# Routing inside the attention of the next batch, gates normalized once, and one cast in four on VectorE

## The chip, the cores and the metric

The kernel runs on 1 core of one Trainium2 chip. The core has a matmul engine (TensorE, PE in the profile), a vector engine (VectorE, DVE), an engine for functions such as the exponential (ScalarE, ACT), a general engine (GpSimd, POOL) and a queue for transfers (SyncE, SP); they run their own instruction streams and meet at semaphores. The metric is device time in microseconds. Before the change it is 2101.02 us, the median of 3 runs (2096.55 to 2104.34).

## The reference

Eight batches of 512 tokens with 128 channels go through four blocks; each is added to its input, and each starts with a LayerNorm without scale or shift.

```python
x = x + attn_a(_layernorm(x), Wq, Wk, Wv, Wo)      # 16 heads of 64, 4 of keys and values, rotary, causal
x = x + ffn(_layernorm(x), Wg, bg, W1, b1, W2, b2) # 8 experts
x = x + attn_b(_layernorm(x), W_qkv, W_out)        # 16 heads of 64, own keys, no mask
x = x + ffn(_layernorm(x), Wg, bg, W1, b1, W2, b2) # the same weights

def ffn(x, Wg, bg, W1, b1, W2, b2):
    gates = softmax(x @ Wg + bg)
    _, top_idx = top_k(gates, 2)
    g = gates * one_hot(top_idx, 8).sum(axis=-2)
    g = g / maximum(sum(abs(g)), 1e-12)
    h = gelu(einsum('btd,edh->bteh', x, W1) + b1)   # exact gelu, 512 hidden
    eo = einsum('bteh,ehd->bted', h, W2) + b2
    return einsum('bte,bted->btd', g, eo)
```

## The kernel before

**Stages.** After the weights have been loaded and split, there are four phases: attention "a", experts 0, attention "b", experts 1. Each float32 operand of the large matmuls is a float16 high half plus a float16 low half, and a product is three matmuls.

**An attention** is a pipeline of steps. A step is a batch and a group of four heads (four steps a batch), and has 16 units: four heads by four chunks of 128 keys. The order in each engine is written out by hand in a table of 16 slots per step (`first_attention`, `second_attention`): slot u stands for unit u, and each word in it is a task. On PE, S makes the scores of a unit three ahead (`pe_scores`, L284 to L288), X mixes the values with the finished unit (`pe_mix`, L308 to L313), m.. makes the scores whose maxima are wanted (`pe_max_scores`, L249), P. and V. are projections of later steps, M. and Y. turn maxima and outputs round, W. is the output projection of the batch before (L330, in step 0), TX turns the normed x of the next batch round. On ACT, E is the exponential of a unit (`act_exp`): L400 writes it as float32, and L402 writes it again as float16 unless the chunk is in `cast_on_dve`; in attention b chunks 1 and 3 are, and there DVE's task R casts it (`dve_cast`, L530). POOL's R subtracts the two into the low half pl (`low_half`, L542), for which X waits. On DVE, m.. takes the maxima (`dve_max`, L603), D divides the output by its sum, L. or C. split or rotate queries and keys, LX normalizes the next batch (`dve_ln`, L496, four instructions xn), XL is its low half (L504), WA adds the output projection to x (L522), ST takes the statistics of the new x (L515). The queue SP places queries, keys and maxima.

**The experts phase** begins with `route_*`, which runs after the attention has ended, batch by batch. DVE normalizes x (L496), ACT and DVE split it, PE turns it round (L232) and makes the logits (L860 to L862); then DVE finds the best two experts in 13 small instructions, each waiting on the one before (L919 to L933). PE counts places with small matmuls (L867 to L875), DVE makes slots (L944 to L950), and POOL scatters the rows to DRAM in order of expert, eight indirect transfers a batch (L1045). Two buffers in `kt` hold the rows to be sent. ACT takes the exponential of the eight logits of each token, and DVE normalizes the gates, per batch (L955 to L964). After the eighth batch, `dve_blocks_table` makes the table of blocks, SP pads the end of each expert's region (`pad_regions`, L1058) and `blocks_sp` loads the first block of 256 rows (L1073) when the padding and all scatters have landed. 39 blocks go through the experts, come back by an indirect transfer (L1249), and `combine_dve` adds them to x.

## Time and profile before

| | us |
|---|---|
| median of 3 runs | 2101.02 |
| profiled execution: time, span | 2105.1, 2103.4 |
| attention a, one batch (from 168.84) | 83.61 |
| attention a, last output projection ends | 748.1 |
| routing after it, and table and padding | 748.1 to 858.44 |
| blocks and return | 858.44 to 1017 |
| attention b, one batch (from 1254.56) | 98.70 |
| routing after it, and table and padding | 1840.6 to 1949.28 |
| blocks and return, output | 1949.28 to 2103.4 |

The span is the time from the first to the last instruction of one execution, on the one core; the run's own time is 1.7 us longer. Every time in the trace counts from the span's start. Busy time is that in which an engine carries out instructions; the list of waits says how long an engine stood still, and for which instruction of which engine. PEld is the loading of weights, which goes on beside PE's matmuls. L with a number is a line of the kernel before.

### The profile page before, as it was taken

The numbers are of one execution on the slowest core, as the hardware profiler recorded it, in microseconds if no ns is written. First come the engines' busy times: TensorE is split into PE (matmuls) and PEld (weight loads), VectorE is DVE, ScalarE is ACT, GpSimd is POOL, SyncE is SP. The second block draws the span as 40 slices with busy tenths as digits, with TensorE's granted clock in tenths as the row PEclk, the third lists the DMA queues.
The fourth block names the chain that finished last, engine by engine and source line by source line (L and its number), as shares of the span: only waits on it lengthen the run. The fifth ranks groups of instructions, "written<-read, shape, count | busy, mean of one in ns | idle before, by whom it ended". The sixth has DMA issues, their size and how long they took to land.

```text
span 2103.4 us, 57711 instructions
## 1 busy us (share of the span) xinstructions
PE 1700.5 (81%) x20832; PEld 1216.6 (58%) x20832; DVE 1625.8 (77%) x3848; ACT 1327.6 (63%) x2904; POOL 1404.1 (67%) x1436
## 2 busy tenths in 40 slices
PE   0899999999999931596399999999999999811793
PEld 0467767677677621495156666666666666610793
DVE  5787787877877657487699889797979797576686
ACT  3586776767767810495178677677778677510793
POOL 1586777767877837376088677787878787656473
PEclk9999999999999965798699999999999999955897
DMA  5212121212221112333232222232222222023235
GB/s 217 58 48 50 43 54 44 54 43 50 48 54 44 36 59 91 85 96 107 72 76 71 58 67 66 65 73 62 66 62 69 63 72 64 11 80 102 77 94 151
DMA packets 172480, 147.43 MB, mean 70 GB/s; under 512 B 23920, under 2 KB 165488, under 8 KB 171696
## 3 DMA queue, kind: packets, MB, share of 16 engines
q1 hardware_dynamic: 163120, 125.11, 23.4%
q0 software_dynamic: 9088, 18.70, 2.9%
q8 instruction: 170, 2.79, 0.6%
q14 instruction: 102, 0.84, 0.1%
HBM read 30.12 MB, written 23.15 MB: 25 GB/s over the span
## 4 chain that ended last, share of the span: by engine, by line
PE 64%; DVE 18%; POOL 5%; issue 5%; DMA 4%; ACT 3%; SPq 2%; DVEq 0%; POOLq 0%; ACTq 0%
PE mx L249 7%; PE st L284 7%; PE st L285 6%; PE pj L330 6%; DVE maxes L603 4%; PE pv L308 4%; PE pv L311 4%; PE pv L313 4%; PE pv L1136 3%; PE pj L207 3%; PE pj L209 3%; PE pj L208 3%; PE tr L321 2%; DVE xn L496 2%; POOL slots_in L1045 2%
## 5 line engine op out<-in xcount | busy, mean ns | idle before, releaser
L542 POOL TENSOR_TENSOR pl<-pf,ph 128x512 f16<-128x512 f32 (+3 forms) x1024 | 994.7, 993 | 393.8 <-ACT ph L402 287.9
L400 ACT ACTIVATE pf<-st 128x512 f32<-128x512 f32 (+3 forms) x1024 | 532.1, 520 | 187.0 <-PE st L288 106.4
L603 DVE TENSOR_REDUCE maxes<-mx 128x1 f16<-128x512 f32 (+3 forms) x1024 | 574.7, 585 | 92.8 <-PE mx L252 56.7
L308 PE MATMUL pv<-vb,ph 128*128 128x66 f16 x3328 | 408.0, 193 | 5.8 <-POOL pl L542 4.3
L311 PE MATMUL pv<-vb,ph 128*128 128x64 f16 x3328 | 407.9, 194 | 0.0
L313 PE MATMUL pv<-vb,pl 128*128 128x66 f16 x3328 | 406.2, 192 | 0.0
L402 ACT ACTIVATE ph<-st 128x512 f16<-128x512 f32 (+3 forms) x768 | 379.9, 495 | 0.0
L308 PEld LDWEIGHTS pv<-vb,ph 128*128 128x128 f16 x3328 | 312.7, 97 | 104.6 <-POOL pl L542 28.3
L249 PE MATMUL mx<-kt,turned 128*128 128x512 f16 (+3 forms) x1024 | 343.4, 343 | 27.3 <-DVE maxes L603 22.5
L284 PE MATMUL st<-turned,kt 128*128 128x512 f16 (+3 forms) x1024 | 347.6, 339 | 3.0 <-ACT ph L402 2.2
L285 PE MATMUL st<-turned,kt 65*128 65x512 f16 (+3 forms) x1024 | 349.8, 342 | 0.0
L311 PEld LDWEIGHTS pv<-vb,ph 128*128 128x128 f16 x3328 | 309.0, 97 | 61.6
L313 PEld LDWEIGHTS pv<-vb,pl 128*128 128x128 f16 x3328 | 310.4, 98 | 0.0
L1249 POOL DMA_INDIRECT returned<-ob,to x156 | 166.3, 1066 | 103.2 <-issue 52.6
L1045 POOL DMA_INDIRECT slots_in<-kt,slot x128 | 125.9, 984 | 104.2 <-DVE slot L950 65.2
L249 PEld LDWEIGHTS mx<-kt,turned 128*128 128x128 f16 x1024 | 100.1, 98 | 115.8 <-DVE maxes L603 65.1
L232 PE MATMUL tr<-ident,xn 128*128 128x128 f16 x256 | 27.1, 270 | 159.5 <-DVE xn L504 158.8
L530 DVE CAST ph<-pf 128x512 f16<-128x512 f32 x256 | 146.5, 572 | 8.4 <-ACT pf L400 6.3
L662 POOL TENSOR_TENSOR el<-rope,eh 128x512 f16<-128x512 f32 (+1 forms) x96 | 110.9, 1155 | 39.6 <-ACT eh L423 39.3
L285 PEld LDWEIGHTS st<-turned,kt 65*128 65x128 f16 x1024 | 99.6, 97 | 34.5
L554 DVE TENSOR_TENSOR y<-pv,rs 128x256 f32<-128x256 f32 x256 | 108.7, 425 | 9.0 <-DVE rs L552 0.2
L426 ACT ACTIVATE eh<-pj 128x512 f16<-128x512 f32 x128 | 76.4, 597 | 62.1 <-PE pj L209 56.0
(194 smaller groups left out, 3811.2 us busy)
## 6 DMA issues: line engine op xcount, KB each, us to landing
turned<-eh SPq DMA_DIRECT2D x256, 128.0 KB, 2.4
kt<-eh SPq DMA_DIRECT2D x320, 64.0 KB, 2.0
turned<-el SPq DMA_DIRECT2D x256, 64.0 KB, 2.1
kt<-el SPq DMA_DIRECT2D x160, 64.0 KB, 2.0
xb<-slots_in SPq DMA_DIRECT2D x78, 129.0 KB
kt<-xn SPq DMA_DIRECT2D x32, 256.0 KB
yt<-returned SPq DMA_DIRECT2D x32, 256.0 KB, 4.3
returned<-ob,to POOLq DMA_INDIRECT x156
```

Of the source, the lines that this page charges most:

```text
L249: last = pe.matmul(m.mx[:, k % 2, 0:keys], m.qt[par][:, h, qt * P:(qt + 1) * P], m.kt[par][:, 0, hk, 0:keys], start=True, stop=not a.causa ...
L284: pe.matmul(out, m.kt[par][:, 0, hk, keys], m.qt[par][:, h, q0:T], start=True, stop=False, skip_group_check=True)
L285: last = pe.matmul(out, m.kt[par][0:HD + 1, 1, hk, keys], m.tt[par][0:HD + 1, h, q0:T], start=False, stop=not a.causal, skip_group_check=True)
L308: pe.matmul(m.pv[:, h % 2, qt, :], m.ph[:, r, q], v[:, kc, hv, 0:VW], start=first, stop=False, skip_group_check=True)
L311: pe.matmul(m.pv[:, h % 2, qt, 0:HD], m.ph[:, r, q], v[:, kc, hv, VW:VW + HD], start=False, stop=False, skip_group_check=True)
L313: last = pe.matmul(m.pv[:, h % 2, qt, :], m.pl[:, r, q], v[:, kc, hv, 0:VW], start=False, stop=(kc == NT - 1), skip_group_check=True)
L400: last = act.activation(m.pf[:, r, q0:T], m.st[:, u % 2, q0:T], ACT.Exp, scale=HD ** -0.5)
L402: last = act.activation(m.ph[:, r, q0:T], m.st[:, u % 2, q0:T], ACT.Exp, scale=HD ** -0.5)
L542: eng.tensor_tensor(m.pl[:, r, q0:T], m.pf[:, r, q0:T], m.ph[:, r, q0:T], ALU.subtract)\
L603: dve.tensor_reduce(m.maxes[:, h // 2, qt, h % 2:h % 2 + 1], m.mx[:, k % 2, 0:(qt + 1) * P if a.causal else T], AX.X, ALU.max).then_inc(s. ...
L1045: pool.indirect_dma_start(out=s.slots_in[:, :], out_offset=bass.IndirectOffsetOnAxis(ap=m.slot[:, r, k, t:t + 1], axis=0), in_=m.send[:, r ...
L1249: pool.indirect_dma_start(out=m.returned[:, :], out_offset=bass.IndirectOffsetOnAxis(ap=m.to[:, block % HOMES, k:k + 1], axis=0), in_=m.ob ...
```

## The change

Routing is no longer a stage. The routing of batch b is cut into tasks with names that begin with r, which stand in the attention's tables and are active while the attention works on batch b + 1: rS (statistics) and rN (norm) in step 0, rH (high half, on ACT), rL (low half, on POOL), rT (turning, on PE), rK, rG (logits, on PE), rA and rB in step 1, rC, rD, rP (places, on PE), rE and rF (slots) in step 2. The eight scatters of the batch stand on POOL as rV (step 2), rX (step 3) and rY (step 0 of the batch after). The last batch is routed after the attention's end, and so are the scatters that are then left. The inverse root of the variance is a power on POOL (rR) instead of a square root on ACT and a reciprocal on DVE. Normed rows for routing have their own place (`m.xr`, in the table memory of the rotary), one buffer `m.send` instead of two, and SP copies the finished rows into its second half (`route_rows`). Logits, marks and maxima of all batches are kept, and the gates are normalized once, in one chain behind the table (`gates_dve`). All matmuls of the routing go to the bank `tr`, which the attention uses for turning; `wait_turning_bank` has each user of that bank wait for the reader of the user before. In attention b, `cast_on_dve` is (1,) instead of (1, 3): for chunk 3 ACT takes the exponential twice and DVE casts nothing. The tables of both attentions are written anew, and other tasks stand in other slots too.

```diff
-    pool = "|".join(["R"] * UNITS)
-    return Attention("b", False, False, GROUP, 4, 2, pe, act, dve, pool, (), (1, 3), ())
+    pool = "R rX rY|rL R|R|R|R|R|R|R rX|R|R rY rY|rV R|R|R|R rR|R|rX R rV"
+    return Attention("b", False, False, GROUP, 4, 2, pe, act, dve, pool, (), (1,), ())
...
+def wait_turning_bank(pe, a, s, st, task):
+    here = turned_in(a, st)
+    at = here.index(task)
+    if at:
+        x, before = st, here[at - 1]
...
+    wait(pe, reader, count)
...
+            elif task in ("rT", "rG", "rP") and main and st.b and st.g == (2 if task == "rP" else 1):
+                wait_turning_bank(pe, a, s, st, task)
...
+def route_turn(pe, m, s, b):
+    wait(pe, s.r.low, s.routed + b + 1)
+    for part in range(2):
+            last = pe.transpose(m.tr16[:, (part * NT + t) * P:(part * NT + t + 1) * P],
+                                m.send[:, t, 0, part * D:(part + 1) * D], m.ident16[:, :])
+    last.then_inc(s.r.turned, 1)
...
+def route_high(act, m, s, b):
+    wait(act, s.r.normed, s.routed + b + 1)
...
+    act.activation(m.send[:, :, 0, 0:D], m.xr[:, :, :], ACT.Copy).then_inc(s.r.high, 1)
...
+def route_scale(pool, m, s, b):
...
+    pool.tensor_tensor(m.rstd[:, tiles], m.var[:, tiles], m.power[:, :], ALU.pow).then_inc(s.r.scaled, 1)
...
+def route_low(pool, m, s, b):
+    wait(pool, s.r.high, s.routed + b + 1)
+    pool.tensor_tensor(m.send[:, :, 0, D:2 * D], m.xr[:, :, :], m.send[:, :, 0, 0:D], ALU.subtract)\
...
+def route_send(pool, m, s, g, b, i):
+    t, k = divmod(i, TOP)
+    if i == 0:
+        wait(pool, s.r.homes, s.routed + b + 1)
+        wait(pool, s.r.slots, s.routed + b + 1)
+        wait(pool, s.r.row_kept, 16 * (s.routed + b + 1))
...
+    elif task == "rN":
+        wait(dve, r.scaled, nth)
...
+        wait(dve, r.low, nth - 1)
+        wait(dve, r.scattered, sent_upto(s, b))
...
+            last = dve.tensor_scalar(m.xr[:, t, :], m.x[:, n * D:(n + 1) * D], m.mean[:, n:n + 1], m.rstd[:, n:n + 1],
+                                     ALU.subtract, ALU.mult)
...
+    elif task == "rK":
+        wait(dve, r.turned, nth)
...
+    elif task == "rE":
+        wait(dve, r.placed, nth)
...
+    gate, total = m.logit[:, :, :], m.gate_sum[:, :]
+    dve.tensor_tensor(gate, gate, over(m.best[:, 0, :]), ALU.subtract).then_inc(s.gate_logit, 1)
+    wait(dve, s.r.exped, s.turn + 1)
+    link(dve.tensor_reduce(total, gate, AX.X, ALU.add))
...
+    def ends(last):
+        for i in range(NT * TOP - sum(slot.count("rY") for slot in a.pool), NT * TOP):
+            route_send(pool, m, s, g, B - 2, i)
+        route_scale(pool, m, s, B - 1)
+        route_low(pool, m, s, B - 1)
+        for i in range(NT * TOP):
+            route_send(pool, m, s, g, B - 1, i)
```

The order on DVE in attention b, around the boundary of steps 0 and 1 of a batch. maxes are the maxima of the next step, ph the cast, el a low half of queries or keys, xn the normed x for the next batch's attention, rope (in the second fence) the normed x for the routing. Before, the stretch around xn:

```order
L554 TENSOR_TENSOR y<-pv,rs 128x4x64
L530 CAST ph<-pf 128x512
L603 TENSOR_REDUCE maxes<-mx 128x1 x3
L530 CAST ph<-pf 128x512
L496 TENSOR_SCALAR xn<-x,mean,rstd 128x128 x4
L603 TENSOR_REDUCE maxes<-mx 128x1
L552 RECIPROCAL rs<-pv 128x4
L554 TENSOR_TENSOR y<-pv,rs 128x4x64
L582 SCALAR_TENSOR_TENSOR el<-pj,eh 128x512
```

After, from the end of step 0 into step 1:

```order
L588 CAST ph<-pf 128x512
L640 SCALAR_TENSOR_TENSOR el<-pj,eh 128x512
L1022 TENSOR_SCALAR send<-first_home 128x2x4
L1026 TENSOR_SCALAR rope<-x,mean,rstd 128x128 x4
L610 RECIPROCAL rs<-pv 128x4
L612 TENSOR_TENSOR y<-pv,rs 128x4x64
L661 TENSOR_REDUCE maxes<-mx 128x1
L648 SCALAR_TENSOR_TENSOR vb<-pj,vb 128x8x64
L661 TENSOR_REDUCE maxes<-mx 128x1 x2
L554 TENSOR_SCALAR xn<-x,mean,rstd 128x128 x4
L661 TENSOR_REDUCE maxes<-mx 128x1
```

xn has moved from slot 10 to slot 1 of step 1, and the four routing instructions of the same kind (L1026) stand at the end of the step before, behind that step's last maximum.

The order on POOL in attention b, from its last batch to its end. pl is a low half of the exponentials, slots_in the scatter, returned the way back from the experts. Before:

```order
L685 MEMSET kt 1x2x2048
L542 TENSOR_TENSOR pl<-pf,ph 128x512 x512
L1045 DMA slots_in<-kt,slot 35072x258 x16
```

After, from the last scatter of step 2 of the last batch:

```order
L967 DMA slots_in<-send,slot 35072x258
L600 TENSOR_TENSOR pl<-pf,ph 128x512
L967 DMA slots_in<-send,slot 35072x258
L600 TENSOR_TENSOR pl<-pf,ph 128x512 x7
L967 DMA slots_in<-send,slot 35072x258
L600 TENSOR_TENSOR pl<-pf,ph 128x512 x5
L967 DMA slots_in<-send,slot 35072x258 x4
L946 TENSOR_TENSOR rstd<-var,power 128x4
L951 TENSOR_TENSOR send<-rope,send 128x4x128
L967 DMA slots_in<-send,slot 35072x258 x8
L1358 DMA returned<-ob,to 9216x128 x78
```

All 64 scatters of a phase stood behind the last low half before; now two stand between the low halves of the last step, four follow the last of them, and the eight of the last batch stand behind its power and its low half.

## Rows read from the trace of the kernel before

**Rows 1.** Page, busy time, share of the span and instructions of each engine.
```profile
PE 1700.5 (81%) x20832; PEld 1216.6 (58%) x20832; DVE 1625.8 (77%) x3848; ACT 1327.6 (63%) x2904; POOL 1404.1 (67%) x1436
```

**Rows 2.** Stretches: length; busy us (count) of PE, PEld, DVE, ACT, POOL; clock; DMA.
```profile
168.84:252.45 83.61, 79.80 (x1045) 58.78 (x1045) 67.58 (x147) 61.81 (x163) 63.03 (x76) 1.00 0.20 49
...
748.10:842.00 93.90, 15.14 (x224) 11.68 (x224) 70.61 (x336) 8.48 (x18) 56.41 (x57) 0.51 0.27 85
...
1254.56:1353.26 98.70, 96.83 (x1193) 63.78 (x1193) 84.60 (x164) 73.36 (x138) 74.63 (x65) 1.00 0.27 66
```

**Rows 3.** Waits of PE: first attention, six batches, 168.84 to 675.92; sum, times, longest.
```profile
PE mx L249 <- DVE maxes L603: 9.7, 15, 1.3
...
PE mx L249 <- DMA turned<-el: 4.3, 5, 1.6
```

**Rows 4.** Waits of PE: second attention, six batches, 1155.85 to 1748.06.
```profile
PE mx L249 <- DVE maxes L603: 6.8, 6, 1.1
```

**Rows 5.** Timeline after the first attention: start, length, instruction, [idle before].
```profile
748.10 0.69 DVE L522 TENSOR_TENSOR x<-pj,x 128x512 f32<-128x512 f32 x1 [9.38 <-PE pj L330]
...
751.79 1.12 DVE L496 TENSOR_SCALAR xn<-x,mean,rstd 128x128 f32<-128x128 f32 x4
...
753.60 0.69 DVE L504 TENSOR_TENSOR xn<-xn 128x512 f16<-128x512 f32 x1 [0.69 <-ACT xn L441]
...
754.35 1.03 PE L232 MATMUL tr<-ident,xn 128*128 128x128 f16 x8 [6.29 <-DVE xn L504]
...
756.17 0.19 PE L860 MATMUL pj<-wg,xt 128*128 128x8 f16 x1 [0.79 <-DVE xt L509]
...
756.48 0.17 PE L862 MATMUL pj<-wg,xt 128*128 128x8 f16 x1
...
759.37 0.19 DVE L933 TENSOR_TENSOR choice<-one 128x32 f16<-128x32 f32 x1
```

**Rows 6.** Timeline, queue of SP, up to the first block load.
```profile
858.44 3.86 SPq L1073 DMA_DIRECT2D xb<-slots_in  x4
```

**Rows 7.** The same after the second attention: x, and the first block load.
```profile
1840.63 0.69 DVE L522 TENSOR_TENSOR x<-pj,x 128x512 f32<-128x512 f32 x1 [12.67 <-PE pj L330]
...
1949.28 2.77 SPq L1073 DMA_DIRECT2D xb<-slots_in  x3
```

**Rows 8.** Timeline, last batch of the first routing and its table.
```profile
837.58 0.19 DVE L933 TENSOR_TENSOR choice<-one 128x32 f16<-128x32 f32 x1
...
839.44 0.18 DVE L950 CAST slot<-slot_f 128x8 uint32<-128x8 f32 x1
...
841.79 0.35 DVE L993 CAST ends<-free 128x8 int32<-128x8 f32 x1
```

**Rows 9.** Group by shape on POOL, whole span: count, busy us, mean ns.
```profile
L662 POOL TENSOR_TENSOR el<-rope,eh 128x512 f16<-128x512 f32 x64 | 74.0, 1156 | 13.0 <-ACT eh L423 12.8
```

**Rows 10.** Tile slots_in: the scatters, ns min/median/max.
```profile
L1045 POOL DMA_INDIRECT slots_in<-kt,slot x128: 952/958/1355, 763.3 to 1942.1; - x128
...
  issue: 39.0, 118
```

**Rows 11.** Groups by shape on DVE, second attention, six batches; busy us, mean ns.
```profile
L530 DVE CAST ph<-pf 128x512 f16<-128x512 f32 x192 | 106.7, 556 | 1.7
...
L496 DVE TENSOR_SCALAR xn<-x,mean,rstd 128x128 f32<-128x128 f32 x24 | 16.8, 759 | 0.0
```

**Rows 12.** Group by shape on ACT, second attention, one batch: count, busy us, mean ns.
```profile
L402 ACT ACTIVATE ph<-st 128x512 f16<-128x512 f32 x32 | 19.2, 599 | 0.0
```

**Rows 13.** One unit of the second attention: PE, then POOL, then PE.
```profile
1300.22 0.38 PE L284 MATMUL st<-turned,kt 128*128 128x512 f16 x1
...
1299.67 4.69 POOL L542 TENSOR_TENSOR pl<-pf,ph 128x512 f16<-128x512 f32 x4 [1.15 <-DVE ph L530]
...
1305.48 0.19 PE L308 MATMUL pv<-vb,ph 128*128 128x66 f16 x1
```

**Rows 14.** Timeline of POOL, last step of the second attention.
```profile
1803.30 11.92 POOL L542 TENSOR_TENSOR pl<-pf,ph 128x512 f16<-128x512 f32 x10 [0.36 <-DVE ph L530]
```

More of the change, by code:

```diff
@@ L663, in pool_split_low, with pool_step @@
         .then_inc(s.split_low, 1)
-def pool_step(pool, m, a, s, st, main=True, prep=True, queries=True):
+def pool_step(pool, m, a, s, g, st, main=True, prep=True, queries=True):
     n, n2 = st.next(), st.next().next()
+    sends, order = {"rV": 2, "rX": 3, "rY": 0}, [x for slot in a.pool for x in slot]
+    sent = {"rV": 0, "rX": order.count("rV"), "rY": order.count("rV") + order.count("rX")}
     for u in range(UNITS):
@@ L1522, in _ @@
             pool.memset(m.ones[:, :], 1.0)
+            pool.memset(m.power[:, :], -0.5)
             pool.memset(m.before[:, :], 1.0)
```

447 lines of the change are left out of this document (248 added, 199 removed).

## The prediction, written before the changed kernel was timed

> **What bounds the kernel now.** I read the busy line first [rows 1]: TensorE (PE) leads with 81% of the span. The reader should not take that as one limit, because it is an average over stages, so the table of stretches comes next [rows 2]. In a batch of the first attention PE is busy 79.80 of 83.61 us, and in a batch of the second 96.83 of 98.70 us, at a granted clock of 1.00: there PE is the bound, and what is added to its stream is paid nearly in full. In the routing stage that follows the first attention, PE is busy 15.14 of 93.90 us at a granted clock of 0.51, VectorE (DVE) 70.61 and GpSimd (POOL) 56.41: this is a serial chain of small DVE instructions, and nothing large stands beside it. The list of PE's waits then says what little PE idles for in the attentions: mostly the maxima that DVE takes, 9.7 us over six batches of the first attention and 6.8 us over six of the second [rows 3, 4], and in the first also the transfer that places queries, 4.3 us [rows 3]. The longest of these waits, 1.3 and 1.1 us, come once a batch in the timeline, behind the four xn instructions of the next batch's LayerNorm (task LX).
>
> **The two routing stages go, a tail stays.** In the first, the attention's last addition to x starts at 748.10 [rows 5] and the first block is loaded at 858.44 [rows 6]: 110.3 us. In the second it is 1840.63 to 1949.28 [rows 7], 108.7 us. Seven of the eight batches now route inside the attention. What stays is the last batch, worked out from the same chain with t = 0 at the addition:
> - In before, the choice of the first routed batch ends at 759.56 (759.37 + 0.19) [rows 5], t = 11.5. The square root on ScalarE (ACT) and the reciprocal become one addition on DVE and one power on POOL of four values per partition. The trace has no power. Its cost lies between nothing and a whole low half on POOL, 1.16 us [rows 9], less what it replaces, which is about 0.5; I take it as even, since four columns are nearer to nothing. The low half itself moves from DVE, 0.69 us [rows 5], to POOL, 1.16 us [rows 9]: +0.5. Choice at t = 12.0.
> - From the end of a choice to the end of its slots the last batch took 837.77 to 839.62 = 1.85 us [rows 8]. Slots at t = 13.8.
> - The table follows directly. From its first cast to the first block load it was 841.79 to 858.44 = 16.65 us [rows 8, 6], most of it the eight transfers that pad the regions, and their landing. First load at t = 30.5.
> - Beside these 16.65 us run eight scatters at 0.96 + 39.0/118 = 1.29 us each [rows 10], so they are issued by t = 24.1 and have 6.4 us to land. The gates, now one chain for all batches, also lie there: the old chain took 2.2 us a batch (839.62 to 841.79) [rows 8]; with eight times the columns at about 1 ns each (the cast of 512 columns takes 556 ns [rows 11]) I estimate 5 us behind a table of 5 us, ready by t = 24. If that cover were gone, the later of the two would be late by what it exceeds 30.5.
>
> So the stages shrink by 110.3 - 30.5 = 79.8 and 108.7 - 30.5 = 78.2, together **158.0 us**. PE's clock costs nothing new here: these terms are already read at 0.51.
>
> **What seven routed batches add in each attention.** On PE: eight transposes, 1.03 us at clock 0.51 [rows 5], so about 0.55 at 1.00; twelve logit matmuls, 756.17 to 756.65 = 0.48 [rows 5]; eight small matmuls for the places, which I price like the logits, 8/12 of 0.48 = 0.3. Sum 1.3 us a batch, on the path.
>
> On DVE: some 27 small instructions at 0.22 us, one copy of 0.7 and four xr instructions that are the twins of xn. A twin costs 0.759 us inside the attention [rows 11], four 3.0. That is about 10 us. In the first attention DVE goes from 67.6 to 78 of 84 us; in the second from 84.6 by +10 and by -16 x 0.556 = -8.9 [rows 11] (one cast of each head goes) to 86 of 99. ACT gets 16 exponentials of 0.599 [rows 12]: 73.4 + 9.6 + 0.6 = 84. POOL gets 8 x 1.29 + 1.16 + the power = 12: 63.0 to 75, and 74.6 to 87 [rows 2]. No engine passes PE. The exchange of cast against exponential is therefore priced at nothing, as is the DVE chain in short pieces; if the cover goes, each costs its excess over PE's length, not its own length.
>
> The four xr are priced apart, because xn shows what such a block does: DVE is held for 3 us, its maxima are late, and PE waits. The bounds are 0 (they stand behind the last maximum of a step, where in the second attention no maximum is due for two slots) and 9.7/6 = 1.6 or 6.8/6 = 1.1 us a batch [rows 3, 4]. I take 1.0 in both, nearer to the row that shows the same instruction. In the first attention, low half L1 and projection P4 move one slot forward and m00 one slot back, so the wait for placed queries, 4.3/6 = 0.7 us a batch [rows 3], goes; what is late next is the maxima, already priced. First attention: 1.3 + 1.0 - 0.7 = 1.6, seven times 11.2. Second: 2.3, seven times 16.1. Together **+27.3 us**. Bounds: all idle of PE gone (3.8 and 1.9 us a batch, rows 2) gives 1.3 - 3.8 and 1.3 - 1.9, seven times -22; nothing of the scatters hidden gives 10.3 us more a batch, +144.
>
> Are the scatters hidden? Behind a waiting scatter stand the low halves, and for these PE's mixing matmuls wait. One unit shows the room [rows 13]: its scores start at 1300.22, its low half is the third of four that fill 1299.67 to 1304.36 and ends at about 1303.2, and the mixing starts at 1305.48. The room is 2.3 us, one scatter takes 1.29, and POOL gains it back since it is idle 12 us of a batch. Two in a row (rY rY, once in each routed batch) need 2.6 and pass it by 0.3, 4 us over 14 batches, which I leave to the range. Hence zero.
>
> **The last batch** of an attention has no next batch's maxima, and POOL is the bound at its end: ten low halves in 11.92 us [rows 14], without a gap. Scatters there are on the path. In the second attention two stand in the last step ahead of its last low half and one in the crowded half step before: 3 x 1.29 = 3.9. In the first POOL has gaps and I count one, 1.3. Together **+5.2 us**. The four sends behind the last low half lie beside the output projection.
>
> **Sum.** The profiled execution took 2105.1 us (span 2103.4 and 1.7 around it). 2105.1 - 158.0 + 27.3 + 5.2 = 1979.6. The median of the runs, 2101.0, is 4.1 below the profiled one; 1979.6 - 4.1 = **1975.5 us**.
>
> **A rule that speaks against it.** Four xn take 1.12 us, 0.28 each, after the attention, where POOL does nothing [rows 5], and 0.759 each inside it [rows 11]: DVE and POOL stand in each other's way. The Trainium skill, SBUF — State Buffer, "A bandwidth-pool intuition that's wrong (but worth ruling out)", tells of an exclusive lock between the two that also keeps POOL from writing a DMA's descriptors, and gives 3.1 us for such a DMA beside a DVE copy instead of 0.62. By that figure each scatter would pass the 2.3 us of room by 0.8, 112 scatters by 90 us, and the time would be about 2065, which lies in case 1 below. The trace agrees that one waits for the other, but its slowest scatter took 1.355 us [rows 10], and the sum goes by its rows.
>
> **Rivals.**
> 1. *The scatters are not hidden.* If each is held up by the four xr or xn in a row (up to 3.0 us), a scatter takes up to 1.29 + 3.0 = 4.3 and exceeds the room by 2.0. For half of them (56) that is 112 us, for one in four 56. For it: four in a row do take 3.0 us inside the attention. Against: the slowest of 128 scatters took 1.355 us [rows 10], though with four xn beside them in each batch of the routing. I take the one in four: about 2031.
> 2. *The new order also fills PE's gaps.* With more S ahead of the maxima, PE's idle goes: -22 instead of +27.3, about 1926 to 1945. For: single waits make up nearly all of PE's idle. Against: DVE is fuller.
> 3. *Slower: POOL becomes the bound.* The place is the sends in steps 0, 2 and 3 of each routed batch. The change loses if the loops lose 158.0 - 5.2 = 153 us, 10.9 a batch. POOL's room is 2.3 us ahead of PE, so eight scatters must take 2.3 + 10.9/8 = 3.7 us each, from where the change is slower. At 4.3 us each it would be 8 x 2.0 = 16 a batch, 224 in all: 1975.5 - 27 + 18 + 224 = about 2190. Against: nearly three times the slowest measured.
> 4. *The change doesn't remove the stage:* if the padding or the rest of the scatters end later than counted, the tail grows from 30.5 towards 40, +19 us for both: 1995. This lies in the range.
>
> **How the numbers follow.** Forecast with case 4: 0.66 (1950 to 2005). Case 1: 0.18 (2005 to 2090). Case 2: 0.12 (below 1950). Case 3: 0.04. The range 1940 to 2025 leaves out the end of case 2, the upper half of case 1 and case 3, some two in ten. 0.5% of 2101 is 10.5 us, about what can be told from no change. Faster by over that needs less than 2090.5: 0.94. Same: 0.02. Slower: 0.04.
>
> **What would show it.** Right: the stretch from the attention's last x addition to the first block load is about 30 us in both; a batch is about 85 and 101 us; DMA_INDIRECT inside the attention keeps a median below 1.1 us; PE's waits on POOL's pl stay under 1 us a batch; waits of mx on maxes grow by about 1 us. Wrong: batches over 88 or 105 us, with PE waiting on pl behind a scatter (case 1) or POOL busy throughout (case 3), or a first block load that waits for scatters or gates rather than for the padding.

## The result, and the profile after

The changed kernel took 2081.15 us (median of 5 runs, 2080.18 to 2086.74), the kernel before 2102.84 us beside it (2096.55 to 2104.34). The ratio is 0.9914, 95% interval 0.9893 to 0.9934: faster by 0.9%. The forecast was 1975.5 us with a range from 1940 to 2025. The direction was right, the size was not: 22 us were gained instead of 125, and the time lies well outside the range.

The first view to read is the page's busy time, engine by engine, as in [rows 1].

```profile
PE 1729.5 (83%) x20832; PEld 1231.3 (59%) x20832; DVE 1630.5 (78%) x3616; ACT 1384.2 (67%) x3012; POOL 1419.5 (68%) x1469
```

DVE has 232 fewer instructions than before and is busy for 5 us longer. Removing instructions did not remove time: those that are left take longer. The next view is the table of stretches, with the columns of [rows 2]: one batch of the first attention and two of the second.

```profile
365.48:459.17 93.69, 82.16 (x1074) 59.83 (x1073) 78.63 (x180) 63.63 (x162) 73.05 (x86) 1.00 0.21 52
1368.57:1474.60 106.03, 98.40 (x1221) 64.74 (x1220) 92.06 (x180) 80.87 (x154) 82.88 (x74) 1.00 0.28 69
1582.67:1691.10 108.43, 101.10 (x1221) 66.25 (x1220) 91.82 (x180) 81.15 (x154) 83.02 (x74) 0.97 0.27 67
```

A batch of the first attention went from 83.61 to 93.69 us [rows 2], while PE's busy time rose by 2.4 us only. PE now stands idle 11.5 us of a batch instead of 3.8. In the second attention the batch went from 98.70 to 106.03 us in the first of the two shown, and idle time of PE from 1.9 to 7.6.

The two rows of the second attention differ by 2.4 us in a column that is easily passed over, the granted clock: 1.00 against 0.97. PE's waits are alike in both, 7.3 and 7.1 us. In both PE works 1.5 us out of 4 and stands still for 2.32 us on end, until maxima are ready. In one batch the clock then stays at 1.00; in the other it is 0.50 from 1598 to 1602, and the same matmul takes 0.61 instead of 0.39 us:

```profile
1383.65 0.39 PE L274 MATMUL mx<-kt,turned 128*128 128x512 f16 x1 [2.32 <-DVE maxes L661]
...
1597.75 0.61 PE L274 MATMUL mx<-kt,turned 128*128 128x512 f16 x1 [2.32 <-DVE maxes L661]
```

Only one of the six batches of the second attention ran at 1.00 throughout; the others had 0.95 to 0.98 and took 106.8 to 109.0 us. Before the change all six had 1.00. So of the 9.1 us that a batch of the second attention grew, some 1.8 us (the mean of 107.8 less 106.0) go with the clock. In the first attention four of six batches had 0.96, but their lengths do not part from the other two (93.9 to 95.7 against 93.7 and 94.4). Why the clock fell after one of two equal waits and not after the other stays open.

The tails came as forecast. In the timeline (start, length, instruction) these rows answer to [rows 5, 6, 7]: the last addition to x of the first attention, the power on POOL that the home rows wait for, the choice, the slots, and on the queue of SP the first block's load, then the same load after the second attention.

```profile
820.07 0.69 DVE L580 TENSOR_TENSOR x<-pj,x 128x512 f32<-128x512 f32 x1 [12.76 <-PE pj L378]
...
823.85 0.17 DVE L1022 TENSOR_SCALAR send<-first_home 128x8 f32<-128x8 f32 x1 [1.16 <-POOL rstd L946]
...
832.15 0.19 DVE L1062 TENSOR_TENSOR choice<-rope,one 128x32 f16<-128x32 f32 x1
...
834.07 0.17 DVE L1080 CAST slot<-slot_f 128x8 uint32<-128x8 f32 x1
...
850.08 0.41 SPq L1182 DMA_DIRECT2D send<-slots_in  x1
...
1925.10 0.40 SPq L1182 DMA_DIRECT2D send<-slots_in  x1
```

From 820.07 to 850.08 it is 30.0 us, and from 1895.47, the last addition of the second attention, to 1925.10 it is 29.6. The sum said 30.5 for both.

The span can now be laid out by these additions (the changed kernel's first and ninth stand at 176.18 and 1152.75). All in us, before and after:

| part | before | after | difference |
|---|---|---|---|
| first attention, six batches | 507.1 | 567.1 | +60.0 |
| its last batch | 64.9 | 76.8 | +11.9 |
| to the first block load | 110.3 | 30.0 | -80.3 |
| second attention, six batches | 592.2 | 646.9 | +54.7 |
| its last batch | 84.0 | 95.8 | +11.8 |
| to the first block load | 108.6 | 29.6 | -79.0 |
| all else | 636.2 | 632.9 | -3.3 |
| span | 2103.4 | 2079.1 | -24.3 |

The stages gave 159.3 us (forecast 158.0). The fourteen batches that hold a routing took back 138.4 us, where the forecast had 27.3 + 5.2 = 32.5. The whole error is in that line: 9 to 12 us a batch instead of about 2.

What does PE wait for there? This is its list of waits (sum, times, longest) over five batches of the first attention, and then over six of the second, beside [rows 3, 4]. The first list adds up to 53 us, the second to 41; the largest entries are shown.

```profile
PE mx L274 <- DVE maxes L661: 22.5, 17, 1.8
PE st L332 <- DMA turned<-rows: 9.2, 10, 1.6
PE tr L921 <- DVE choice L1062: 7.5, 5, 1.5
PE pj L247 <- DVE rope L634: 5.8, 8, 0.9
...
PE mx L274 <- DVE maxes L661: 16.9, 10, 2.3
PE pj L232 <- DVE el L640: 11.2, 6, 1.9
PE pv L356 <- POOL pl L600: 8.8, 18, 0.6
```

The wait for the placed queries is all but gone (0.5 us), as forecast. But the waits for maxima grew from 9.7 us in six batches to 22.5 in five, and new waits stand beside them. Three quarters of the time in either list ends with a DVE instruction: DVE is late, though it is busy for 84% of a batch of the first attention and 87% of one of the second. Why it is late can be read from the groups by shape (count, busy us, mean ns), four batches of the first attention and then five of the second:

```profile
L554 DVE TENSOR_SCALAR xn<-x,mean,rstd 128x128 f32<-128x128 f32 x16 | 15.1, 1003 | 0.0
L1011 DVE SCALAR_TENSOR_TENSOR half<-half 128x4 f32<-128x4 f32 x4 | 4.3, 1077 | 0.1
L1014 DVE SCALAR_TENSOR_TENSOR var<-var,half 128x4 f32<-128x4 f32 x4 | 3.2, 792 | 0.1
L1062 DVE TENSOR_TENSOR choice<-rope,one 128x32 f16<-128x32 f32 x4 | 3.6, 898 | 0.0
...
L588 DVE CAST ph<-pf 128x512 f16<-128x512 f32 x80 | 67.6, 845 | 7.2 <-ACT pf L458 7.2
L1026 DVE TENSOR_SCALAR rope<-x,mean,rstd 128x128 f32<-128x128 f32 x20 | 14.4, 778 | 0.0
L1007 DVE TENSOR_TENSOR half<-bn 128x4 f32<-128x4 f32 x5 | 5.8, 1155 | 0.0
L1047 DVE TENSOR_TENSOR t<-t,best 128x32 f32<-128x32 f32 x5 | 5.4, 1080 | 0.2
```

Instructions on four columns take about 1 us here; the very same ones after the attention take a fifth to a seventh of that, 0.16 us for L1011 and for L1014 in the timeline of the last batch, with POOL idle. In the attention the statistics of a batch lie so, DVE first, then the matmul of PE that waits for the maximum behind them, and then what POOL does meanwhile:

```profile
368.93 0.57 DVE L1007 TENSOR_TENSOR half<-bn 128x4 f32<-128x4 f32 x1
...
369.49 0.39 DVE L1009 TENSOR_TENSOR mean<-bn 128x4 f32<-128x4 f32 x1
369.91 1.08 DVE L1011 SCALAR_TENSOR_TENSOR half<-half 128x4 f32<-128x4 f32 x1
370.92 0.16 DVE L1012 TENSOR_SCALAR mean<-mean 128x4 f32<-128x4 f32 x1
371.11 0.80 DVE L1014 SCALAR_TENSOR_TENSOR var<-var,half 128x4 f32<-128x4 f32 x1
372.02 0.42 DVE L661 TENSOR_REDUCE maxes<-mx 128x1 f16<-128x256 f32 x1
...
372.49 0.39 PE L274 MATMUL mx<-kt,turned 128*128 128x512 f16 x1 [1.82 <-DVE maxes L661]
...
368.80 0.67 POOL L600 TENSOR_TENSOR pl<-pf,ph 128x256 f16<-128x256 f32 x1
369.43 0.43 POOL L600 TENSOR_TENSOR pl<-pf,ph 128x128 f16<-128x128 f32 x1
369.82 1.15 POOL L600 TENSOR_TENSOR pl<-pf,ph 128x512 f16<-128x512 f32 x1
370.98 0.91 POOL L600 TENSOR_TENSOR pl<-pf,ph 128x384 f16<-128x384 f32 x1
372.19 1.04 POOL L946 TENSOR_TENSOR rstd<-var,power 128x4 f32<-128x4 f32 x1 [0.30 <-DVE var L1016]
```

POOL works through four low halves without a gap. Add start and length: they end at 369.47, 369.86, 370.97 and 371.89. The four long ones of DVE's instructions (L1007, L1009, L1011, L1014) end at 369.50, 369.88, 370.99 and 371.91, each 0.02 to 0.03 us behind the end of a low half. These four last until the POOL instruction beside them is done. The block of seven instructions takes from 368.93 to 372.11, about 3.2 us instead of about 1, and the maximum behind it comes so late that PE stands still for 1.82 us. In the list of the first attention no wait for maxima is longer. So the theory to be tested: routing inside costs 9 to 12 us a batch because its instructions on DVE, and DVE's casts beside them, are drawn out by POOL's work and come late, and PE with them. The rivals: the new order itself, the number and chain of the instructions, the scatters, the exchange of a cast for an exponential, and POOL being late by itself.

### The profile page after: what moved, and what is told of

It reads as the page before. It is cut to its first block, busy times and chain, and to the rows that moved or that the text cites. A ratio compares the mean times of both kernels' runs of the same rounds, so it can differ in the third digit from the quotient of the medians.

```text
span 2079.1 us, 57278 instructions
## 1 busy us (share of the span) xinstructions
PE 1729.5 (83%) x20832; PEld 1231.3 (59%) x20832; DVE 1630.5 (78%) x3616; ACT 1384.2 (67%) x3012; POOL 1419.5 (68%) x1469
## 4 chain that ended last, share of the span: by engine, by line
PE 49%; DVE 26%; POOL 12%; issue 6%; DMA 3%; SPq 2%; ACT 2%; DVEq 0%; POOLq 0%; ACTq 0%
DVE maxes L661 7%; POOL pl L600 6%; PE pj L378 6%; PE mx L274 5%; PE st L332 5%; PE st L333 5%; PE pv L356 3%; POOL slots_in L967 3%; PE pv L1245 3%; PE pv L359 3%; PE pv L361 3%; PE pj L232 2%; DVE ph L588 2%; PE pj L234 2%; PE pj L233 2%
## 5 line engine op out<-in xcount | busy, mean ns | idle before, releaser
L600 POOL TENSOR_TENSOR pl<-pf,ph 128x512 f16<-128x512 f32 (+3 forms) x1024 | 981.0, 980 | 347.8 <-ACT ph L460 202.7
L661 DVE TENSOR_REDUCE maxes<-mx 128x1 f16<-128x512 f32 (+3 forms) x1024 | 574.2, 584 | 81.9 <-PE mx L277 57.5
L460 ACT ACTIVATE ph<-st 128x512 f16<-128x512 f32 (+3 forms) x896 | 455.6, 508 | 0.0
L356 PE MATMUL pv<-vb,ph 128*128 128x66 f16 x3328 | 414.7, 194 | 23.9 <-POOL pl L600 21.3
L356 PEld LDWEIGHTS pv<-vb,ph 128*128 128x128 f16 x3328 | 315.0, 98 | 141.2 <-POOL pl L600 68.4
L332 PE MATMUL st<-turned,kt 128*128 128x512 f16 (+3 forms) x1024 | 354.2, 346 | 12.3 <-DMA turned<-rows 10.8
L333 PE MATMUL st<-turned,kt 65*128 65x512 f16 (+3 forms) x1024 | 355.9, 348 | 0.0
L359 PEld LDWEIGHTS pv<-vb,ph 128*128 128x128 f16 x3328 | 313.0, 98 | 51.1 <-issue 3.0
L967 POOL DMA_INDIRECT slots_in<-send,slot x128 | 126.1, 985 | 56.6 <-issue 31.4
L332 PEld LDWEIGHTS st<-turned,kt 128*128 128x128 f16 x1024 | 100.1, 98 | 50.4 <-issue 10.0
L588 DVE CAST ph<-pf 128x512 f16<-128x512 f32 x128 | 106.3, 830 | 21.8 <-ACT pf L458 21.7
L612 DVE TENSOR_TENSOR y<-pv,rs 128x256 f32<-128x256 f32 x256 | 108.6, 424 | 8.7
L277 PE MATMUL mx<-mask_q,ident 128*128 128x128 f16 x512 | 114.4, 224 | 0.0
```

The lines of the kernel that those rows point to most:

```text
L332: pe.matmul(out, m.kt[par][:, 0, hk, keys], m.qt[par][:, h, q0:T], start=True, stop=False, skip_group_check=True)
L333: last = pe.matmul(out, m.kt[par][0:HD + 1, 1, hk, keys], m.tt[par][0:HD + 1, h, q0:T], start=False, stop=not a.causal, skip_group_check=True)
L356: pe.matmul(m.pv[:, h % 2, qt, :], m.ph[:, r, q], v[:, kc, hv, 0:VW], start=first, stop=False, skip_group_check=True)
L359: pe.matmul(m.pv[:, h % 2, qt, 0:HD], m.ph[:, r, q], v[:, kc, hv, VW:VW + HD], start=False, stop=False, skip_group_check=True)
L460: last = act.activation(m.ph[:, r, q0:T], m.st[:, u % 2, q0:T], ACT.Exp, scale=HD ** -0.5)
L600: eng.tensor_tensor(m.pl[:, r, q0:T], m.pf[:, r, q0:T], m.ph[:, r, q0:T], ALU.subtract)\
```

## The experiments

Batch lengths below are means over the six full batches of an attention, read between x additions of one profiled execution each. Comparisons are against the kernel before, on the same chips. In these sets of runs its median lay between 2099.5 and 2103.3 us, so a difference of under 4 us between two medians says little. The new kernel has 94.5 and 107.8 us a batch, the kernel before 84.5 and 98.7.

**Parts of the change alone.** First the new order without the routing in it, and with two casts in four (one of the lines; the others follow the changed tables with the r tasks left out).

```diff
-    pe = ("m00 S X V0|M1 m01 S m02 X|S X V1|S m03 TX X m10|S X Y0|m11 P0 S X|m12 S X P1 m13|Y1 S m20 X|"
+    pe = ("S M1 X|m00 V0 S m01 X|S X m02 V1 TX|m03 S X|m10 Y0 S m11 X P0|m12 S Y1 X m13|S X|S P1 X m20|"
```

> Routing stays a stage of its own, as before; only the other tasks of both attentions stand in the new order (with the waits for the turning bank that it needs), and chunks 1 and 3 are still cast on DVE. Theory A, the routing work itself is what lengthens a batch by 10 and 8 to 10 us: the batches stay at 84 and 99 us, and the time within 10 us of before, 2102. Theory B, the new order costs it (scores first in a slot, M0 and Y tasks moved, placed rows late): the batches come out at 88 and 103 or more, the time at 2150 or more.

2103.4 us, ratio 1.002 (1.0003 to 1.0037), batches of 83.6 and 99.9 us: theory A. Then the same with one cast in four.

```diff
-    pool, (), (1, 3), ())
+    pool, (), (1,), ())
```

> As the run with the order alone, and in the second attention chunk 3 is not cast on DVE but taken twice by ACT. Theory C, the exchange costs: the second attention's batch is 2 us or more longer than with the order alone, because ACT keeps each score bank longer. Theory A: no difference beyond 0.5 us a batch, since ACT goes from 73 to 83 of 99 us and DVE has less.

2069.35 us, ratio 0.9862 (0.9834 to 0.9891): faster than both kernels, and against both theories, of which one expected a loss and the other no difference. The batches are 83.1 and 95.6 us. In the second attention PE has nothing to wait for at all: its list of waits is empty, and the second of these stretches (columns as in [rows 2]) shows it busy throughout.

```profile
256.52:338.44 81.92, 79.38 (x1046) 59.31 (x1045) 67.37 (x147) 62.19 (x161) 62.91 (x76) 1.00 0.21 50
1342.20:1437.80 95.60, 95.60 (x1194) 64.38 (x1192) 77.14 (x147) 79.87 (x153) 73.00 (x64) 1.00 0.28 68
```

Four of the six batches of the first attention take 81.9 us, as the one shown; the third takes 87.95, which lifts the mean. The kernel before has such a third batch too (87.91), the changed kernel has none; its cause stays open. So the difference of the means below rather understates what the routing costs in the first attention.

So the order is not to blame; it carries the lighter DVE well. Against this kernel routing inside costs 94.5 - 83.1 = 11.4 and 107.8 - 95.6 = 12.2 us a batch. That eats the two stages, and 12 us more: the part of the change with the large diff loses, the small one wins.

The exchange in the old order, and the exchange undone in the changed kernel:

> The kernel before with one edit: in the second attention only chunk 1 is cast on DVE. With the new order this edit gave 4.3 us a batch. If what it takes away is the wait of DVE and POOL for each other, it does not hang on the order: the batch falls from 98.7 to about 94.5 to 95.5, the total to 2068 to 2075. If the gain needs the new order: less than 1.5 us a batch, total above 2090.

2100.1 us, ratio 0.9999 (0.9987 to 1.0012), batches of 84.2 and 99.0 us. Nothing, while e1 against e2 shows 99.9 - 95.6 = 4.3 us a batch. In the last batch, where no maxima of a next batch are due, the exchange takes off 6 us in either order (84.0 to 78.2, and 84.5 to 78.5, in the profiled executions), but in the six full ones the gain belongs to neither edit alone. The waits of PE over the second attention (1200 to 1700 us, some five batches) show a part of the reason: in the old order they are for maxima, in the new one with two casts for POOL, and the exchange removes only the latter.

```profile
PE mx L249 <- DVE maxes L603: 9.1, 5, 1.8
```

(old order, one cast in four) and

```profile
PE pv L328 <- POOL pl L558: 9.0, 20, 0.6
```

(new order, two casts in four: POOL's low half waits for the cast). Of the 4.3 us a batch 2.4 were idle time of PE; the other 1.9 went out of its busy time (97.6 to 95.6), and why is open.

> The changed kernel with chunk 3 cast on DVE again (1, 3). Theory A (DVE is what is late): the second attention gets slower, by 3 to 6 us a batch, total about 2105 to 2125. Theory C (ACT's second exponential is what is late): faster, about 2060. The first attention does not change in either.

2113.5 us, ratio 1.0073 (1.0045 to 1.0101); the second attention's batches are 112.2 instead of 107.8 us. The exchange that the prediction priced at nothing is worth 32 us in the changed kernel, 4.4 a batch and 3.4 in the last one. This is as theory A had it.

> The changed kernel with the tables of before, into which the routing tasks are put (xr right behind the last maximum, the places two slots later than in the change, so that PE need not wait for the choice), and cast (1,). Theory B, that the new order and the routing tasks go badly together in the first attention: a batch there falls from 94 to 88 to 90 and the total to about 2040. Theory A or D: 93 to 96 and 106 to 109, total 2070 to 2100.

This one has before's tables with the r tasks set into them, some in other slots than in the change. 2153.12 us, ratio 1.0239 (1.022 to 1.0259), batches of 97.1 and 115.6: slower than either theory had it. The new order, with its places for the r tasks, is worth 72 us once the routing is inside.

**Taking suspects out.** All leave work out, so their times are prices and no offers: the statistics and the choice of batches 1 to 6 (e4), the scatters of batches 0 to 6 (e5), three of four xr (e6), and all of these (e9). The first of the six batches still holds the full routing of batch 0 in e4, e6 and e9, so the price of a batch is a little more than the mean shows. In e5 and e9 the experts work on rows of zeros, so of these two the batches are the part to compare.

```diff
+    if 0 < b < B - 1 and task in ("rS", "rB", "rC"):
+        dve.sem_inc(r.linked, LINKED[task])
+        return
```

```diff
-                route_send(pool, m, s, g, st.b - 1 - (task == "rY"), sent[task])
```

```diff
-        for t in range(NT):
+        for t in range(NT if b in (0, B - 1) else 1):
```

> The changed kernel, but for batches 1 to 6 of each attention DVE leaves out the seven instructions of the statistics and the eleven that find the two experts (the marks of batch 0 are used again, so the output differs); turning, logits, xr, places, slots and all scatters stay. 18 of 33 small DVE instructions go. Theory A in the form that small DVE instructions with two SBUF operands each wait for a POOL instruction of up to 1.1 us and make the maxima late: the batches fall by 3 to 5 us each, total about 2030 to 2045. If the scatters or xr are the cause: by less than 1.5 us a batch, total above 2060.

> The changed kernel without the scatters of batches 0 to 6; the experts then work on rows of zeros, so the output and the stages after each attention are not to be compared, only the length of a batch in each attention (94 and 108 us in the changed kernel). Theory A (DVE instructions late): below 1.5 us a batch less in the first attention. Theory D, the scatters on POOL hold up the low halves and with them scores and exponentials: 4 us or more less in a batch of either attention.

> The changed kernel, but in batches 1 to 6 only one of the four xr instructions is issued (three tiles of four keep the rows of batch 0). If the four in a row are what makes the maxima late (my 1.0 us a batch), a batch of each attention falls by about 0.7 to 1.5 us; theory D expects nothing beyond 0.3.

| left out | us | ratio | a batch, first / second |
|---|---|---|---|
| nothing | 2081.15 | 0.9914 (0.9893 to 0.9934) | 94.5 / 107.8 |
| small instructions (e4) | 2051.52 | 0.9775 (0.9748 to 0.9802) | 93.3 / 104.5 |
| scatters (e5) | 2045.38 | 0.9729 (0.9703 to 0.9754) | 92.0 / 106.0 |
| three xr of four (e6) | 2056.92 | 0.9784 (0.9756 to 0.9811) | 94.1 / 105.4 |
| all three (e9) | 1976.98 | 0.9404 (0.9384 to 0.9425) | 87.6 / 100.0 |

> The changed kernel, and batches 1 to 6 leave out all three suspects at once: the statistics and the choice (rS, rB, rC), three of four xr, and the scatters of batches 0 to 6 (the experts then work on zeros). Alone they gave 29.6, 24.2 and 35.8 us. Theory A: each cost stands by itself, so the three add up: about 90 us off, some 1991 us, batches of about 90 and 99 us, where the new order without routing has 81.9 and 95.6; the rest, 8 and 4 us, is then the two images of PE, the copy, the two halves, the row transfer, and waits in their chain. Theory B: they all relieve the same wait, and the second and third bring little: about 2030 us, batches of 92 and 103. Theory C: with all gone the batches fall to 84 and 98, and nothing is left to explain: about 1945.

None of the three single runs fell clearly to one of its theories. The small instructions gave 1.2 and 3.3 us a batch where 3 to 5 or under 1.5 had been expected, the scatters 2.5 and 1.8 (under 1.5, or 4 and more), the xr 0.4 and 2.4 (0.7 to 1.5, or 0.3). Part of this is the clock: between batches at 1.00, e4 has 103.1 and e6 104.6 us in the second attention against 106.0, so 2.9 and 1.5.

The three give 29.6 + 35.8 + 24.2 = 89.6 us one by one, and 104.2 together. This lies between theories A and C. They do not relieve the same wait. In a batch of the second attention they come to 7.5 one by one and 7.8 together, so each stands by itself; in the first it is 4.1 and 6.9, so there one cleared suspect helps the next. With all three gone the first attention is still 4.5 us a batch above e2, the second 4.4. In the first the wait for rows fell to 0.9 us, without anything of it having been touched (the list of e9 from 271 to 743 us).

```profile
PE mx L274 <- DVE maxes L661: 18.4, 15, 1.8
...
PE st L332 <- DMA turned<-rows: 0.9, 2, 0.7
```

The scatters themselves were never slow. In the changed kernel they took 954/983/1177 ns (minimum, median, maximum), against 952/958/1355 in [rows 10]. What one costs lies behind it. In the second attention DVE's busy time falls from 92 to 88 us a batch when they go, though DVE carries out the same 180 instructions. In the first it stays at 78.5, and what is won there comes otherwise, as the next experiment shows for one wait.

**Two waits of the list.** The queue of SP explains the wait for rows: in one batch the row of maxima is ready at 515.03 (ACT), but stands behind four transfers of queries, which wait for a low half on POOL (el).

```profile
515.63 1.16 POOL L725 TENSOR_TENSOR el<-rope,eh 128x512 f16<-128x512 f32 x1
...
516.82 0.61 SPq L779 DMA_DIRECT2D turned<-eh  x1
517.47 0.61 SPq L781 DMA_DIRECT2D turned<-el  x1
518.12 0.61 SPq L779 DMA_DIRECT2D turned<-eh  x1
518.77 0.60 SPq L781 DMA_DIRECT2D turned<-el  x1
519.42 0.62 SPq L797 DMA_DIRECT2D turned<-rows  x1
...
521.22 0.38 PE L332 MATMUL st<-turned,kt 128*128 128x512 f16 x1 [0.85 <-DMA turned<-rows]
```

```diff
+            sp_place_rows(sp, m, s, st, 1)          # ahead of the queries
             wait(sp, s.split_low, n.count(3, 3))
             sp_place_queries(sp, m, s, n, 1, 2)
-            sp_place_rows(sp, m, s, st, 1)
```

> The changed kernel with one order turned round on SP's queue, in the first attention alone: the row of maxima of the step (ready at 515.03 in the batch looked at) goes ahead of four transfers of queries, which wait for a low half on POOL until 516.79. Scores wait for this row twice a batch, 0.85 + 0.79 us. Theory A: these waits are paid in full and go: 8 x 1.6 = 13 us, about 2068 us, the first attention's batches at 92.3. Theory B: the queries, now 0.6 us later, or the maxima take their place, and nothing is gained: 2081 us, batches of 94.

2072.25 us, ratio 0.9857 (0.984 to 0.9873): 8.9 us below the changed kernel. The row's wait is gone from the list, and the batches are 93.1 instead of 94.5. So 1.4 of 1.6 us a batch were real, nearly as theory A had it. It is a plain gain to take with the change.

```diff
-    m22 W1 W2 W3 S rP X m23|S rG P3 X|            (PE)
+    m22 W1 W2 W3 S X m23|S rG P3 X rP|
-    m22 WA R rE LX ST|rF R|m23 C3 R|               (DVE)
+    m22 WA R LX ST|R rE|m23 C3 R rF|
```

> As the run with the row first, and in the first attention the small matmuls for the places (rP) and what follows on DVE (rE, rF) stand one slot later, so that PE doesn't wait 1.5 us a batch for the choice. Theory A: that wait is paid in full as well: 7 x 1.5 = 10 us below the run with the row first, about 2058 us, batches of about 91. Theory B: PE is held elsewhere in the batch by the same late DVE, so the wait only moves: as the run with the row first.

2075.38 us, ratio 0.9869 (0.9851 to 0.9887). No gain over the run before it, and in the first attention's profile a loss: 94.1 us a batch against 93.1. This is theory B. The wait for the choice left the list, and the others grew by as much: maxima 23.8 to 26.0, projections behind rope 5.2 to 8.7, POOL's low halves 3.2 to 4.8 us over five batches. This wait was a place where PE met a late DVE, not a cause.

**Is it the meeting of DVE and POOL?** Two twins test it. In both, POOL's low halves of the exponentials compute 8 columns instead of up to 512; all else is there, the mixing matmuls too. One is the changed kernel, the other e2, with the routing as a stage.

```diff
-    eng.tensor_tensor(m.pl[:, r, q0:T], m.pf[:, r, q0:T], m.ph[:, r, q0:T], ALU.subtract)
+    eng.tensor_tensor(m.pl[:, r, q0:q0 + 8], m.pf[:, r, q0:q0 + 8], m.ph[:, r, q0:q0 + 8], ALU.subtract)
```

> The changed kernel, and POOL's low halves of the exponentials (L600) compute 8 columns instead of up to 512 in both attentions; the mixing matmuls are all there. To be compared with its twin that routes in a stage. Theory A, DVE and POOL hold each other up: with POOL nearly empty the small instructions of the routing take 0.15 to 0.2 us in the attention, as in the tail, not 0.4 to 1.1, and the price of routing a batch inside falls from 12 us (94.0 against 81.9, and 108 against 95.6) to the work on PE, 3 to 4 us; the kernel is then some 100 us faster than its twin. Theory B, it is the number of instructions and the length of their chain: the price stays near 8 to 12 us a batch, and the kernel is within 40 us of its twin.

> The twin: the kernel before with the new order and one cast in four (2069.4 us), and the same low halves of 8 columns. Both theories: batches of the attentions at PE's own length, some 80 and 94 us, the two stages as before, so about 2040 us. Theory A: the twin that routes inside is some 100 us faster; theory B: by less than 40.

| | inside | stage | inside against stage, a batch |
|---|---|---|---|
| full low halves | 2081.15 us; 94.5 / 107.8 | 2069.35 us; 83.1 / 95.6 | +11.4 / +12.2 |
| low halves of 8 columns | 1924.97 us; 84.7 / 97.0 | 2032.06 us; 79.7 / 95.2 | +5.0 / +1.8 |

The ratios are 0.9151 (0.9125 to 0.9178) and 0.966 (0.9632 to 0.9688). POOL is busy for 36 us of a batch in the first attention of the inside twin and for 23 in the second, instead of 73 and 83. Then routing inside is 107 us faster than the stage; with POOL's full work it is 12 us slower. (The inside kernels also normalize the gates once; the last run below puts that at some 4 us.) The number of instructions and their chain are the same in both lines, so they are not what costs the greater part: in the first attention 6.4 of 11.4 us a batch hang on POOL's low halves, in the second 10.4 of 12.2.

The twins take away two things at once: what POOL does to DVE's instructions, and POOL's own work, which can itself be late. How much each is worth was not measured apart. The lists of the changed kernel put little on the latter: 2.0 of 53 us of waits in the first attention end with a low half pl, 8.8 of 41 in the second, and the wait for rows, 9.2 of the 53, stands behind a low half el in the batch shown above. And all twelve full batches of the inside twin ran at a clock of 1.00, so what the clock cost is in the difference too. The stage's twin gained 37 us from the emptier POOL, the changed kernel 156. Groups of the inside twin over the second attention, to be held against those of the changed kernel above:

```profile
L661 DVE TENSOR_REDUCE maxes<-mx 128x1 f16<-128x512 f32 x315 | 209.4, 686 | 19.5 <-PE mx L274 16.8 <-issue 0.3
L588 DVE CAST ph<-pf 128x512 f16<-128x512 f32 x79 | 33.0, 417 | 6.5 <-ACT pf L458 6.5
L1026 DVE TENSOR_SCALAR rope<-x,mean,rstd 128x128 f32<-128x128 f32 x20 | 5.5, 334 | 0.0
L1047 DVE TENSOR_TENSOR t<-t,best 128x32 f32<-128x32 f32 x5 | 1.0, 191 | 0.2
L1007 DVE TENSOR_TENSOR half<-bn 128x4 f32<-128x4 f32 x5 | 0.8, 152 | 0.0
```

The cast fell from 845 to 417 ns, the xr from 778 to 334, L1047 from 1080 to 191, L1007 from 1155 to 152. The maxima, which are read from PSUM, take what they took in the changed kernel (683 ns there in the batch from 1368.57 on). The Trainium skill, SBUF — State Buffer, "Who interferes with whom", has the same division: a DVE instruction with two inputs in SBUF contends with a POOL instruction that reads SBUF, copies, casts and tensor-scalar instructions can enter a two-port mode in which they contend with POOL as well, and a reduction never does. The rows agree in each of the five groups; that it is the port which made them long is argued from this and was not measured by itself.

What remains in the second attention, 1.8 us, is mostly PE's own work: PE is busy for 96.50 us of a batch in one twin and 95.23 in the other, 1.3 us as forecast. In the first, 5.0 us remain. PE's own work is 2.2 of them (80.92 against 78.72 us busy in whole batches); the rest is waits, half of them for rotated queries and keys (rope).

**A better version.** The third part of the change, gates normalized once, without the first: the routing remains a stage, in e2's order and casts.

```diff
-        wait(dve, s.exped, b + 1)
-        link(dve.tensor_reduce(m.t2[:, :], m.gate_exp[:, :, :], AX.X, ALU.add))
...
+    gates_dve(dve, m, s)
```

> The kernel before with the new order, one cast in four (as in the run that took 2069.4 us), and the gates normalized once for all batches behind the table; the routing stays a stage of its own. Theory A: the gate chain of 2.2 us is on the path of seven of eight batches of both stages, less the transposes of the next batch that run beside it (1.0 us): 14 x 1.2 = 17 to 14 x 2.2 = 31 us off, 2038 to 2053 us. Theory B: the stage's batch of 11.7 us is set by something that the chain stands beside (scatters of 7 us, the next batch's LayerNorm): about 2069 us, no change.

2064.88 us, ratio 0.9817 (0.9783 to 0.9851). This is the fastest kernel here that does all the work, but not clearly ahead of e2, as the intervals overlap. The stage shrank from 107.7 to 105.0 us only, where 8 to 15 had been expected of each. The time lies between the two theories. The chain of waits over 25 us of it says why, in shares of that stretch:

```profile
by line: POOL slots_in L1081 33.5%; issue 21.0%; DMA slots_in<-kt,slot 19.5%; PE tr L232 4.2%; DVE xt L525 2.8%; DVE xn L520 2.8%; DVE xn L512 2.7%; DVE t L945 1.6%; DVE rope L948 1.6%; DVE t L946 1.6%; DVE t L965 1.6%; DVE best L944 1.6%; 
```

With the gates gone the scatters, the pauses between them and their landing hold the stage for about three quarters of the time. The second theory was the better one.

## Why the prediction was wrong, step by step

- **The stages go, a tail stays: right.** 30.0 and 29.6 us against 30.5; choice at t = 12.3 against 12.0, slots at 14.2 against 13.8. The power on four values was taken as even with what it replaces, nearer to nothing than to a low half. It took 1.04 us, close to the other end, and yet the choice came only 0.3 us later than the sum had it.
- **What seven routed batches add: wrong, and this is the step that failed.** +27.3 us were forecast, and with the last batches +32.5; it was +138.4. The step is the sentence "No engine passes PE", by which DVE's chain, and POOL's, were priced at nothing beyond the four xr. Busy time below PE's is not the test. The busy times themselves came out near the forecast in the first attention: DVE 78.6 us (forecast 78), ACT 63.6, POOL 73.1 (75). Yet PE stood idle 11.5 us a batch there. What counts is when an instruction on which PE waits comes, and a block of 3.2 us on DVE made a maximum late and PE stand still for 1.8. e4, e5 and e6 each gave 24 to 36 us though no engine was full. Four terms in it:
  - "some 27 small instructions at 0.22 us", 5.9 us from rows of the routing stage. The 28 of them took 0.37 us on average in either attention, 10.3 and 10.5 us, and some 0.8 to 1.2. The rows had a warning which the prediction itself quoted under the rule that speaks against the change: xn took 0.28 us after the attention and 0.759 in it. It was applied to the four xr and to the scatters, and not to the small instructions and the casts.
  - Four xr at 0.759 us, 3 us, and 1.0 us a batch for the maxima behind them. In the first attention they took 0.38 us each, which by luck made up for a third of what the small ones had been put too low, and leaving three out gave 0.4 us. In the second they took 0.778 us each, as forecast, and leaving three out gave 2.4.
  - The casts of the second attention at 0.556 us. They took 0.845, and DVE came to 92 us instead of 86.
  - The clock of PE. The sum has it at 1.00 in the attentions, as before the change. It was 0.95 to 0.98 in five of six batches of the second, worth some 1.8 us a batch.
- **The exchange priced at nothing: wrong.** It is worth 4.3 us a full batch of the second attention, in the new order alone. In the old order the price of nothing would have held for these (e8).
- **PE's own work, 1.3 us a batch: too low in the first attention.** PE was busy 82.16 instead of 79.80 us, and the twins differ by 2.2. In the second it was 98.40 instead of 96.83, and the twins differ by 1.3, as forecast.
- **The scatters: right by their rows, wrong in effect.** None took over 1.18 us, and case 1 of the rivals, with scatters of 4.3 us, did not happen; that 2081 us lies in its band, and nearer to the 2065 of the rule that speaks against the change than to the sum, is luck. Yet leaving them out gives 36 us, 2.5 us a batch in the first attention, 1.8 in the second and 4.6 in the last batch of the second. The room of 2.3 us ahead of PE was the wrong measure, as it leaves out what else waits for POOL: DVE in the second attention, the row of maxima in the first.
- **The wait for placed queries goes: right in the list, but nothing was gained by it.** The wait for rows on the same queue took its place, 9.2 us over five batches.
- **Signs named in advance.** The bound set for "wrong", batches over 88 or 105 us, was passed, but not in the way named there: PE waits on POOL's low halves are 8.8 us over six batches of the second attention, 1.5 a batch, and those on maxima 22.5 over five and 16.9 over six. The rival that should have been on the list is the first one with DVE in place of the scatter: small instructions and casts that grow longer beside POOL, and maxima that come late behind them.

## What to carry to other kernels

Work that moves from a stage where one engine is alone into one where DVE and POOL both read SBUF has to be priced by rows from the destination, also for instructions of a few columns: take what the same instruction, or its nearest twin, takes there. A chain that waits for maxima has no use for DVE's average; look at the longest block between two of them. Compare the granted clock of batches as well: here PE's longer waits came with a lower clock in five of six batches of the second attention. When a change has three parts, run each alone: here the smallest one, one cast less beside a new order, gave more than the whole gain, and the largest took some of it back.

## What the runs showed of the hardware

- A subtraction of 8 columns on POOL took 208 ns (L600 in e13), the power of 4 columns 1041 ns in the same attention (L946).
- A DVE cast of 128x512 took 556 ns in the old order [rows 11], 660 in e2, 845 in the changed kernel and 417 in the twin with POOL busy for 23 us of a batch. POOL's share does not set this length alone: it was busy for 76% of a batch in the old order and in e2, and 78% in the changed kernel.
- DVE's reductions of 128x512 from PSUM stayed at 683 to 687 ns in all of them.
- PE stood still for 2.32 us in two batches alike. In one the granted clock stayed at 1.00, in the other it was at half, the lower level of 1.2 GHz, from 1598 to 1602, and that batch was 2.4 us longer.
